# Query shifts carried by DMA instead of transposing products, and up products in three passes

## The edit

The turn steps, their PSUM bank and the shift steps go. T now has a place of its own for each unit, and after each reduce SyncE issues two DMAs of 128 x 2 elements (1 KB), each from a column pair of T straight into one row of Q; the score products wait for the DMAs' semaphores. Query tiles of the max products take every second query, so that the two maxima on one partition are neighbours in the row. The up products are split into high and low rounded parts: three fp32r passes instead of one float32 product, with the high part of the tokens made on ScalarE (uhi), the low part on GpSimd (ulo) and the low part of the weights on VectorE. n_hi and n_lo lie where cx was, so uhi waits for the last readers of cx. V is two tiles. All the lists of steps are new; normalise and hidden steps are shared otherwise between VectorE and GpSimd, and the fill steps (idle products) stand elsewhere and are 8 products more by the lists.

```diff
-TURNS = 2
+RING = 8
...
 POOL_ORDER = """
-expand mixdn mixup nmul.0.0 nmul.0.1 load wsplit nmul.1.0 nmul.1.1 hid.0.0 hid.0.1 hid.0.2 hid.0.4 hid.0.6
-hid.1.1 hid.1.2
+expand mixdn mixup nmul.0.0 load ulo.0 nmul.0.2 ulo.1 wsplit nmul.1.0 nmul.1.1 nmul.1.2 hid.0.0 hid.0.3 hid.0.4
+hid.0.6 hid.1.6
+"""
+SP_ORDER = """
+ld.0.1 ld.1.0 ld.0.0 ld.3.1 ld.1.1 ld.2.1 ld.3.0 ld.2.0 ld.5.0 ld.5.1 ld.4.0 ld.4.1 ld.6.0 ld.7.0 ld.6.1 ld.8.1
...
-        T = sb("T", [D, TURNS, 2, D])
+        T = sb("T", [D, UNITS, JOINT, 2], f32r)
...
-        w_up = sb("w_up", [D, BLK, D])
+        w_up_hi, w_up_lo = (sb(n, [D, BLK, D], f32r) for n in ("w_up_hi", "w_up_lo"))
...
+        def turned_waited(eng, U, i):
+
+            if fresh(eng, turned_in[i][U % RING], 32 * (U // RING + 1)):
+                eng.wait_ge(turned_in[i][U % RING], 32 * (U // RING + 1))
...
-                    q0 = b * SEQ + qt * D
+                    half = slice(b * SEQ + qt, (b + 1) * SEQ, 2)
...
-                        last = mm(two("max", U, i)[:, jj, qt * SEQ:(qt + 1) * SEQ], Q[rows, g, q0:q0 + D],
+                        last = mm(two("max", U, i)[:, jj, qt * SEQ:(qt + 1) * SEQ], Q[rows, g, half],
...
-            def turn(t):
-
-                take()
-                for U in reversed(TURN_UNITS[t]):
-                    for i in (1, 0):
-                        after(pe, "red", U, i)
...
-                for qt in range(2):
-                    for j in range(JOINT):
-                        rows = slice(32 * j, 32 * j + 32)
-                        last = mm(bank("turn", t)[rows, qt * D:(qt + 1) * D], T[:, t % TURNS, qt, rows], EYE)
-                give(last, "turn", t)
-
             def scores(U, i):
                 l, b, g = unit(U)
                 take()
-                after(pe, "shift", turned_with(U))
+                turned_waited(pe, U, i)
...
+            def three(to, w_high, w_low, high, low, start=True, stop=True):
+
+                mm(to, w_high, high, start=start, stop=False)
+                mm(to, w_high, low, start=False, stop=False)
+                return mm(to, w_low, high, start=False, stop=stop)
+
             def up(c, k):
                 take()
-                after(pe, "normed", norm(1, c))
+                after(pe, "ulo", c)
                 after(pe, "fwr", 3)
-                give(mm(bank("up", c, k), w_up[:, k, :], xn[:, chunk(c)]), "up", c, k)
+                give(three(bank("up", c, k), w_up_hi[:, k, :], w_up_lo[:, k, :], n_hi[:, :], n_lo[:, :]), "up", c, k)
...
+            def turn(U, i):
+
+                l, b, g = unit(U)
+                after(sp, "red", U, i)
+                if U >= RING:
+                    turned_waited(sp, U - RING, i)
+                for j in (2 * i, 2 * i + 1):
+                    sp.dma_start(Q[32 * j + g:32 * j + g + 1, g, queries(b)].bitcast(f32), T[:, U, j, :].bitcast(f32))\
+                        .then_inc(turned_in[i][U % RING], 16)
...
+            def low_rows(c):
+                after(pool, "uhi", c)
+                finish(nc.gpsimd.tensor_tensor(n_lo[:, :], xn[:, chunk(c)], n_hi[:, :].bitcast(f32), ALU.subtract),
+                       "ulo", c)
...
+            def high_rows(c):
+
+                after(act, "normed", norm(1, c))
...
+                finish(nc.scalar.activation(n_hi[:, :], xn[:, chunk(c)], ACT.Copy), "uhi", c)
...
-            def shift(t):
-
-                l, b, g = unit(TURN_UNITS[t][0])
-                n = len(TURN_UNITS[t])
-                dst = Q[:, g:g + n, queries(b)]
-                filled(dve, "turn", t)
-                finish(nc.vector.tensor_tensor(dst, bank("turn", t)[:, 0:SEQ].unsqueeze(1).broadcast_to([D, n, SEQ]),
-                                               dst.bitcast(f32), ALU.add), "shift", t)
```

More of the change, by code:

```diff
@@ L30 @@
 BANKS = 7
-TURNS = 2
 PUNITS = 3
+RING = 8
 SPREADS = 4
 BQ, BK, BO, BCON, BDOWN, BUP, ONES = 0, 2, 4, 6, 7, 8, 12
[L38 to L43, removed]
-PE_ORDER = """
-fill.7:0 centre.0:0 kproj.0.0:1 centre.1:2 avg.0:3 kproj.0.1:4 avg.1:5 fill.1:6 qproj.0.0:6 ksel.0.0.2:0
-ksel.0.1.3:3 fill.2:1 qsel.0.0.1:1 ksel.0.0.0:4 ksel.0.1.2:6 qsel.0.0.0:5 ksel.0.1.0:2 ksel.0.0.3:3
@@ new lines @@
+fill.7:0 centre.0:0 fill.2:1 avg.0:1 centre.1:2 kproj.0.0:3 fill.1:4 qproj.0.0:4 kproj.0.1:5 fill.2:6 avg.1:6
+ksel.0.0.0:0 qsel.0.0.0:1 ksel.0.0.1:4 qsel.0.0.2:2 ksel.0.1.2:3 ksel.0.1.1:5 ksel.0.0.3:6 max.0.0:01
+max.0.1:23 ksel.0.1.3:5 qsel.0.0.1:6 kproj.1.0:4 max.1.0:01 ksel.0.0.2:6 centre.2:5 max.1.1:23 ksel.0.1.0:6
+kproj.0.2:0 max.2.0:12 qproj.0.1:3 ksel.1.0.2:4 max.2.1:56 qsel.0.0.3:1 avg.2:2 qsel.0.1.0:3 max.3.0:45
+max.3.1:01 fill.3:6 max.4.0:34 sc.0.0:56 fill.2:2 sc.0.1:02 qsel.0.1.1:1 fw.1:5 max.4.1:34 sc.1.0:12
@@ new lines @@
+ksel.1.0.3:0 ksel.0.2.1:5 fill.3:6 max.5.0:12 qsel.0.1.3:6 ksel.0.2.0:3 max.5.1:45 ksel.1.0.1:0 qsel.0.1.2:6
+vproj.0:12 qproj.0.2:3 fw.2:0 sc.1.1:45 ksel.0.2.2:6 ksel.1.0.0:1 max.6.0:23 pv.0 max.6.1:01 sc.2.0:45
+qsel.0.2.0:2 sc.2.1:36 pv.1 max.7.0:01 sc.3.0:46 max.7.1:23 qsel.0.2.1:5 fw.0:4 sc.3.1:01 max.8.0:56 sc.4.0:23
+pv.2 max.8.1:01 sc.4.1:24 max.9.0:56 pv.3 sc.5.0:34 sc.5.1:01 qsel.0.2.2:2 max.9.1:56 qsel.0.2.3:0 max.10.0:23
+pv.4 ksel.0.2.3:4 max.10.1:56 sc.6.0:01 sc.6.1:23 fw.3:4 pv.5 sc.7.0:15 sc.7.1:06 max.11.0:23 pv.6 max.11.1:45
@@ new lines @@
+max.12.0:23 pv.7 max.12.1:01 sc.8.0:46 kproj.1.1:5 vproj.1:23 sc.8.1:04 out.0.0:1 sc.9.0:04 max.13.0:23
+fill.1:6 centre.3:6 max.13.1:01 sc.9.1:24 avg.3:3 sc.10.0:45 max.14.0:01 sc.10.1:26 pv.8 pv.9 max.14.1:01
+sc.11.0:23 sc.11.1:46 pv.10 ksel.1.1.2:5 max.15.0:01 sc.12.0:36 up.0.0:4 up.0.1:2 up.0.3:5 up.0.2:6 max.15.1:01
+pv.11 sc.12.1:34 sc.13.0:56 sc.13.1:01 down.0:2 sc.14.0:34 sc.14.1:05 sc.15.0:16 centre.5:2 pv.12 sc.15.1:03
+avg.5:4 pv.13 pv.14 pv.15 qproj.1.0:5 fill.4:2 qsel.1.0.2:2 qsel.1.0.0:6 qsel.1.0.1:3 ksel.1.1.0:1 qsel.1.0.3:0
@@ new lines @@
+out.0.1:4 ksel.1.1.1:5 max.16.0:01 centre.4:3 max.16.1:45 max.17.0:01 avg.4:6 max.17.1:45 fill.4:2 sc.16.0:23
+max.18.0:45 fill.5:6 max.18.1:01 max.19.0:23 up.1.0:6 up.1.2:4 max.19.1:01 up.1.3:5 max.20.0:23 up.1.1:6
+sc.16.1:01 ksel.1.1.3:5 max.20.1:23 down.1:4 sc.17.0:26 max.21.0:01 sc.17.1:35 centre.6:4 max.21.1:01 avg.6:6
+max.22.0:23 sc.18.0:05 pv.16 sc.18.1:14 max.22.1:23 sc.19.0:56 qproj.1.1:0 max.23.0:45 sc.19.1:23 pv.17
+sc.20.0:26 max.23.1:45 qsel.1.1.3:1 qsel.1.1.1:3 qsel.1.1.0:0 pv.18 sc.20.1:26 max.24.0:45 sc.21.0:03 fill.2:1
@@ new lines @@
+max.24.1:12 pv.19 sc.21.1:34 max.25.0:56 qsel.1.1.2:0 sc.22.0:12 pv.20 max.25.1:45 sc.22.1:06 sc.23.0:23
+max.26.0:01 max.26.1:45 pv.21 sc.23.1:36 max.27.0:01 pv.22 max.27.1:45 sc.24.0:26 pv.23 max.28.0:01 sc.24.1:36
+sc.25.0:24 fill.3:5 max.28.1:34 max.29.0:01 sc.25.1:25 pv.24 max.29.1:01 max.30.0:56 sc.26.0:34 out.1.0:2
+sc.26.1:01 sc.27.0:34 max.30.1:56 centre.7:2 sc.27.1:14 max.31.0:56 avg.7:3 pv.25 max.31.1:12 sc.28.0:04
+sc.28.1:56 pv.26 logits.0:3 sc.29.0:05 sc.29.1:14 sc.30.0:26 pv.27 gate.0.0:3 sc.30.1:15 sc.31.0:24 pv.28 pv.29
@@ new lines @@
+sc.31.1:06 comb.0:5 pv.30 pv.31 gate.0.1:4 gate.0.2:1 gup.0.2:2 gup.0.0:6 gate.0.3:0 gup.0.3:3 gup.0.1:4
+gate.0.4:5 gate.0.5:6 dn.0.0 dn.0.1 out.1.1:4 gate.0.6:1 gup.0.4:0 centre.8:2 gup.0.5:3 gate.0.7:5 avg.8:4
+dn.0.2 gup.0.6:0 gup.0.7:1 dn.0.3 dn.0.4 logits.1:6 gate.0.8:3 gate.1.0:2 dn.0.5 gup.1.0:4 gate.1.1:0 gup.1.1:6
+gate.1.2:5 dn.0.6 comb.1:1 dn.0.7 dn.0.8 gate.1.3:2 gup.1.3:3 gate.1.4:0 gate.1.5:6 gate.1.6:4 gate.1.7:2
+gup.1.2:5 gup.1.4:1 dn.1.0 dn.1.1 gup.1.5:3 dn.1.2 dn.1.3 gup.1.6:5 gup.1.7:6 dn.1.4 gate.1.8:0 dn.1.5 dn.1.6
@@ L79 @@
+dn.1.7 dn.1.8
 """
 DVE_ORDER = """
[L81 to L95, removed]
+xcopy.0 normed.0 qlo.0.0 xcopy.1 klo.0.0 klo.0.1 normed.1 kev.0.1.1 qev.0.0.2 kev.0.0.1 red.0.0 red.0.1 red.1.0
@@ new lines @@
+red.1.1 klo.1.0 red.2.0 qlo.0.1 red.2.1 klo.0.2 red.3.0 red.3.1 red.4.0 qev.0.1.1 fwr.1 red.4.1 red.5.0
+normed.2 red.5.1 qev.0.1.2 vev.0 qlo.0.2 fwr.2 red.6.0 red.6.1 qev.0.2.0 red.7.0 red.7.1 fwr.0 red.8.0 red.8.1
+red.9.0 qev.0.2.2 red.9.1 red.10.0 red.10.1 shuf.0.0 fwr.3 red.11.0 red.11.1 red.12.0 shuf.0.1 red.12.1
+nmul.0.1 vev.1 resid.0.0 red.13.0 klo.1.1 red.13.1 xcopy.3 red.14.0 normed.3 red.14.1 kev.1.1.2 red.15.0
+red.15.1 ocopy.0.2 ffnadd.0 xcopy.5 shuf.0.2 normed.5 ocopy.0.3 shuf.0.3 qlo.1.0 nmul.0.3 qev.1.0.1 kev.1.1.0
@@ new lines @@
+qev.1.0.0 resid.0.1 red.16.0 red.16.1 xcopy.4 red.17.1 normed.4 red.17.0 red.18.0 red.18.1 red.19.0 red.19.1
+red.20.0 red.20.1 ffnadd.1 red.21.0 red.21.1 xcopy.6 red.22.0 normed.6 red.22.1 red.23.0 qlo.1.1 red.23.1
+qev.1.1.0 qev.1.1.3 red.24.0 red.24.1 ocopy.1.0 red.25.0 shuf.1.0 red.25.1 red.26.0 red.26.1 red.27.0 red.27.1
+red.28.0 shuf.1.1 red.29.0 red.28.1 red.29.1 red.30.0 resid.1.0 red.30.1 xcopy.7 red.31.0 normed.7 red.31.1
+xl.0 routing.0 shuf.1.2 wcopy.0 ocopy.1.3 shuf.1.3 prod.0.0 nmul.1.3 prod.0.1 hid.0.1 prod.0.2 prod.0.3 hid.0.2
@@ L96 @@
+resid.1.1 prod.0.4 prod.0.5 xcopy.8 normed.8 hid.0.5 prod.0.6 xl.1 routing.1 prod.0.7 hid.0.7 prod.0.8 wcopy.1
```

(125 more changed lines are left out.)

64 lines of the change are left out of this document (4 added, 60 removed).

## The program it belongs to

```python
scores = jnp.einsum('bhqd,bhkd->bhqk', q, k) / jnp.sqrt(jnp.float32(dh))
attn = jax.nn.softmax(scores, axis=-1)
out = jnp.einsum('bhqk,bhkd->bhqd', attn, v)
...
h = jnp.einsum('bsd,dh->bsh', x, W_exp) + b_exp
h = butterfly(h, up_weights, D_HIDDEN)
h = jax.nn.gelu(h + up_bias, approximate=False)
```

## The kernel as it stood

| what | value |
|---|---|
| time, median of 2 runs | 210.01 us (209.61 to 210.41) |
| time of the profiled execution | 207.85 us |
| its span | 205.9 us |
| TensorE busy | 196.4 us (95%) |
| VectorE busy | 153.9 us (75%) |
| ScalarE busy | 145.5 us (71%) |
| GpSimd busy | 55.5 us (27%) |
| chain that ended last | TensorE 84%, VectorE 6%, ScalarE 5%, DMA 2%, issue 1% |
| granted TensorE clock | 1.00 |

### Its profile

The page is one execution under the profiler, slowest core; times in us unless marked ns, Lnnn a source line. Parts: engine busy times, 40 slices in busy tenths (PEclk is TensorE's granted clock), DMA queues, the critical chain, the costliest instruction groups (busy, mean ns, idle before and its releaser), DMA issues.

```text
span 205.9 us, 4286 instructions
## 1 busy us (share of the span) xinstructions
PE 196.4 (95%) x1722; PEld 110.4 (54%) x1727; DVE 153.9 (75%) x245; ACT 145.5 (71%) x261; POOL 55.5 (27%) x72
## 2 busy tenths in 40 slices
PE   7899899999999999987999999999999999999993
PEld 3464566564665544443444556564567755766640
DVE  0499889799896864179975989999775665795482
ACT  2756765979887999961895998987999946613230
POOL 7958930048046000068000000040000242300400
PEclk9999999999999999999999999999999999999999
DMA  5950000000005300000000000000000452004541
GB/s 157 370 202 3 0 0 5 2 3 0 3 0 194 140 0 0 0 5 0 0 0 3 0 5 0 3 0 3 0 5 6 136 193 82 0 6 145 174 143 51
DMA packets 6083, 10.50 MB, mean 51 GB/s; under 512 B 1152, under 2 KB 3120, under 8 KB 5936
## 3 DMA queue, kind: packets, MB, share of 16 engines
q1 hardware_dynamic: 4208, 5.90, 9.2%
q0 software_dynamic: 848, 3.53, 4.5%
q10 hardware_dynamic: 1008, 0.80, 1.2%
HBM read 9.64 MB, written 0.59 MB: 50 GB/s over the span
## 4 chain that ended last, share of the span: by engine, by line
PE 84%; DVE 6%; ACT 5%; DMA 2%; issue 1%; SPq 0%; DVEq 0%; ACTq 0%
PE PS L363 61%; PE OB L363 23%; DVE T L1010 3%; DMA x<-xT 2%; DVE attn L1040 1%; ACT P L867 1%; DVE k_lo L947 1%; ACT K L833 1%; ACT sq L843 1%; ACT sq L856 1%; ACT sq L859 1%; DVE x L1054 0%; DVE xn L998 0%; DVE sums L1034 0%; DVE Q L1019 0%
## 5 line engine op out<-in xcount | busy, mean ns | idle before, releaser
L1010 DVE TENSOR_REDUCE T<-PS 128x4 f32<-128x1024 f32 x64 | 76.7, 1219 | 5.1 <-PE PS L363 4.4
L867 ACT ACTIVATE P<-PS 128x512 f32<-128x512 f32 x128 | 68.1, 603 | 14.1 <-PE PS L363 13.4
L363 PE MATMUL OB<-P,V 128*32 128x256 f32 x512 | 33.4, 384 | 0.1
L363 PE MATMUL PS<-K,Q 32*128 32x256 f32 x256 | 28.2, 323 | 0.5 <-ACT sq L859 0.3
L363 PEld LDWEIGHTS PS<-K,Q 32*128 32x128 f32 x256 | 17.6, 183 | 17.1 <-ACT P L867 6.9
L363 PE MATMUL PS<-Q,K 32*128 32x256 f32 x256 | 25.6, 319 | 0.5 <-DVE Q L1019 0.3
L363 PEld LDWEIGHTS PS<-Q,K 32*128 32x128 f32 x256 | 16.5, 183 | 11.7 <-ACT P L867 5.0
L920 ACT ACTIVATE gate_t<-PS 128x512 f32<-128x512 f32 (+1 forms) x18 | 10.3, 596 | 16.1 <-DVE prod_t L1119 12.0
L779 POOL TENSOR_TENSOR hid_t<-spread,prod_t 128x512 f32<-128x512 f32 x7 | 9.2, 1321 | 46.1 <-DMA spread<-comb_out 37.0
L363 PEld LDWEIGHTS OB<-P,V 128*32 128x32 f32 x512 | 14.3, 109 | 10.6 <-ACT P L867 0.9
L767 POOL TENSOR_TENSOR attn<-o_raw,sums 128x512 f32<-128x512 f32 x4 | 5.1, 1280 | 44.9 <-ACT sums L886 44.8
(11 more groups left out here) (125 smaller groups left out, 320.9 us busy)
## 6 DMA issues: line engine op xcount, KB each, us to landing
spread<-comb_out SPq DMA_DIRECT2D x32, 128.0 KB, 3.0
w_gu<-gu POOLq DMA_DIRECT2D x1, 1024.0 KB, 6.0
w<-w2p POOLq DMA_DIRECT2D x1, 512.0 KB, 5.8
e_up<-eup POOLq DMA_DIRECT2D x1, 508.0 KB, 5.7
e_dn<-edn POOLq DMA_DIRECT2D x1, 508.0 KB, 6.0
w_exp<-wexp POOLq DMA_DIRECT2D x1, 258.0 KB, 6.0
x<-xT SPq DMA_DIRECT2D x2, 128.0 KB, 3.4
cx<-ctxT SPq DMA_DIRECT2D x2, 128.0 KB, 3.9
```

The costliest lines, as they stand in the source:

```text
L363: return nc.tensor.matmul(out, lhsT, rhs, start=start, stop=stop)
L867: finish(nc.scalar.activation(P[:, (JOINT * U + j) % (JOINT * PUNITS), :, :].rearrange("p k q -> p (k q)"), PS[:, FILLED["sc", U, j // 2][ ...
L1010: finish(nc.vector.tensor_reduce(dst, two("max", U, i).rearrange("p j (t s) -> p j t s", t=2), AX.X, ALU.max, negate=True), "red", U, i)
```

## On the chip

The edit cost 0.92% of the run time.

The changed kernel takes 211.5 us (210.9 to 213.2 us) where the kernel before takes about 209.7 us: the ratio is 1.0092, with a 95% interval of 1.0057 to 1.0127. The change, forecast to gain 6.5 us, made the kernel a little slower, by 1.8 us.

The account below looks back on a forecast made before the run. The prediction took TensorE to bound the kernel (busy 95% of the span, 84% of the chain): 210 - 8 (TensorE) + 2.5 (exposed latency), with 1 us for what VectorE gives back, about 203.5 us, range 197.5 to 209.5.

Parts of the forecast that it names:

- the three to four units by which the maxima run ahead: Attention stages: this lead hides some 3 us from reduce to scores, except at the start of each layer's attention.
- 2.5 us exposed: Latency left unhidden: 1 us at each layer's attention start, plus the low part on GpSimd; +2.5 us together.
- The forecast's way to the other side: 8-byte pieces make all 128 DMAs slow, 5 us and more; scores wait in every unit; 214 us; slower by over 2%: 0.13.
- 8 us off TensorE: Net on TensorE: 7.5 us of transposing steps and 1.3 us of up products go, 1 us of idle products returns.
- a transposing step at 0.45 us: TensorE: 17 transposing steps go, estimated at about 0.45 us each of their own time, 7.5 us in all.
- the forecast had 1.3: TensorE: 8 up products, three-pass at 0.70 us in place of float32 at 0.86 us, save 1.3 us.
- the one for what comes back: TensorE: up to 8 more idle products of some 0.2 us each, mostly where it would wait anyway; +1 us.
- the forecast charged 1 us: Start of each layer's attention: the latency of the moves of maxima is not hidden there; 1 us each.
- The 11.1 us of shifts: VectorE loses 17 shifts, 11.1 us of work and 5.3 us of waiting, and gains almost nothing.
- The 1 us that the forecast gave for this: 1 us off the time for what VectorE gives back, its maxima being ready earlier in the attention stages.

## Afterwards

### Why the prediction was wrong

**The direction: a transfer that the forecast did not look at.** The forecast said that the way of a maximum to its row of Q, two issues on SyncE and a DMA of 1.6 to 3.0 us, is hidden by the three to four units by which the maxima run ahead, and left 2.5 us exposed in all. The time of the DMA is right (2.0 us is the median of the 128 moves) and the hiding too, except at one place. In the middle of the first layer's attention GpSimd loads 1.7 MB of expert weights; while that runs the moves of maxima land in 5.7 us, the longest of all in 8.4. TensorE then stood still for 3.6 us, and its granted clock averaged 0.72 in the 6 us after. Moving that load to the pause between the layers, and nothing else, took the changed kernel from 211.3 to 205.9 us; the kernel before took 208.8 us on the same chip. So 5.4 us, more than the whole loss of 1.8 us, hang on this one collision. It is the main cause of the measured outcome.

The 5.4 us are not all wait. Followed step by step against the kernel with the load moved, TensorE falls back by 3.7 us at the gap and by 1.1 us in the low clock behind it; the remaining 0.6 us lie before the gap and in the last stage and were not explained.

The lead that was to hide the move was there, and was spent before the move was issued. TensorE stood still for maxima that had been ready at 46.3 us, 15.7 us before it wanted them at 62.0. SyncE issues moves in the order of its own list, and in it the moves of later units stood in front, one of them waiting for a reduce that ended at 52.3 us; so the second of the two moves that were needed went out at 58.3 us and landed at 65.5. Even with the load moved they land only 0.9 us before TensorE wants them. The forecast counted the lead from the reduce; it had to be counted from the issue. Whether another order of SyncE's list would have spared the gap with the load in its place was not tried.

That the move and the load are issued by different engines does not keep them apart. The Trainium skill, in "DMA: Bandwidth & Descriptors", section "Issuing engines are not separate DMA queues", says that DMAs started by different engines run on the same 16 DMA engines and interleave there; the trace agrees that they are not apart, with 5.7 us beside the load against 2.0 us away from it. How the load delays a move inside the DMA engines the traces do not tell. With the 1 MB part of the load cut into four DMAs of which each waits for the last, and the rest of it moved to the pause, the moves landed in 2.6 us beside it, 3.8 at most.

The forecast's way to the other side was that pieces of 8 bytes make each of the 128 moves slow, 5 us and more, and the time 214 us. The pieces were not slow by themselves; beside another transfer they were. The page of the kernel before had the warning: its DMA row has two slices of 5 and 3 tenths, with 194 and 140 GB/s, in the middle of attention, where until then no step waited for a DMA.

**The size: TensorE did not lose 8 us.** With the collision away the kernel takes 206 us: 2.9 us less than the kernel before on that chip, where the forecast had 6.5. The forecast took 8 us off TensorE; its busy time went from 196.4 to 193.4 us, by 3.0 (some 4 by estimate, since five idle products lack their record in the trace before). What goes was not put too high. The forecast put a transposing step at 0.45 us, 7.5 us in all, without a row for that number; in the trace of the kernel before such a step mostly holds TensorE for 0.55 to 0.57 us up to the start of the next product, 9.7 us for all 17 (start us, us, what):

```profile
66.66 0.62 PE L363 MATMUL PS<-cst,T 128*32 128x128 f32 x16
67.21 1.13 PE L363 MATMUL PS<-sq,cst 128*128 128x512 f32 x2
```

An up product takes 0.69 us in three passes, from its start to the start of the next, in place of 0.91 us, so 1.8 us go there where the forecast had 1.3. The term that failed is the one for what comes back: the forecast had 1 us, and it was about 8. Counted in the same way, from each product's start to the start of the next, the score and max products hold TensorE for 40.3 us in place of 35.8, of which the forecast had nothing although the diff changes them; the idle products hold it for 11.5 us in place of 8.3 (about 1 us of this is the five missing records), and the experts' second products for 13.0 us in place of 11.4. Waits shorter than a product's own record are within these figures.

For the score and max products the diff changes two things: the stationary tile of the max products takes every second query, and the new lists pair the products otherwise. The traces tell them apart in part. In the kernel before four of these products start together (within 40 ns) 54 times, with the load moved 36 times, so that they need 227 starts in place of 208. Where two pairs of max products follow each other directly, they start 229 ns apart in place of 222, which agrees with the 191 ns of a weight load in place of 183; over 128 pairs that is an estimate of 0.9 us. So the larger part of the 4.5 us is put down to the order, and not to the stride. No run changed either alone.

**What does not explain the rest.** In the second layer's attention the changed kernel, its load moved, gains nothing on the kernel before: from the start of the 65th exponential to the end of the last it takes 55.2 us in place of 55.1. I held first VectorE's reduces, then ScalarE's exponentials to pace it. Halving the 32 reduces of that layer took 16 us of work from VectorE and left the time at 205.6 us; the same in the kernel before gave a ratio of 1.0029. Halving its 64 exponentials took 12 us from ScalarE and left 206.0 us. Both fell. That TensorE's list paces it is what remains, with the products that came back as the reason for it, and was not shown by a run of its own.

**The last stage.** The first copy of the routing weights to DRAM is issued 4.8 us earlier than in the kernel before when the load is moved (152.86 against 157.70 us), the second 2.2 us earlier (181.64 against 183.83), and the end comes 1.8 us earlier. So 3 us of the lead are lost there, of which the forecast had nothing. Two of the experts' 32 three-pass products more than before lie behind that copy (31 against 29), 1.4 us at 0.7 us each. And TensorE waits 1.2 us for two hidden tiles, where it waited for none before. One of these waits is behind the first copy, whose readers are issued 2.95 us after it in place of 1.60. These two terms are 2.6 of the 3 us. No run took this stage apart; its order is new too.

**What held.** The latency of the moves is hidden almost everywhere. The first score product starts 0.9 us later than before (22.99 against 22.09 us, with the load moved), where the forecast charged 1 us. Between the last exponential of the first layer and the first of the second lie 14.6 us in place of 13.7, near the 1 us charged there too; that the latency of the moves is the reason is not shown. The 11.1 us of shifts left VectorE, but its work fell by about 5 us only (153.9 to 149.0 us, with the load moved), since it took over other steps. The 1 us that the forecast gave for this is shown by no run: in the second layer 16 us less work on VectorE gained nothing.

### What to carry to other kernels

When a step is moved from a compute engine to a DMA, look in the page for every other transfer that runs in the same stretch, whoever issues it: a load that cost nothing before can become a wait of TensorE as soon as something small and urgent runs beside it. Put bulk loads where no urgent move is on its way, before judging the new path; here one word in a list was worth 5.4 us. Count the lead of such a move from its issue and not from when its data are ready, since the issuing engine has a list of its own. And count what the new form does to the work that stays (the layout of an operand, the pairing of products, the fillers), not only what it removes.

### What the runs showed of the hardware

A DMA of 1 KB, from 128 partitions of 8 bytes each into one row, lands in 2.0 us (median of 128), against 2.9 us for one of 128 KB; with the load moved the slowest of the 128 took 3.5 us. Beside 1.7 MB from another queue the same move took up to 8.4 us. A stand of TensorE of 3.6 us was followed by a granted clock of 0.72 in the next 6 us, which cost 1.1 us more. The wait of 2.8 us in the profiled execution with the load in pieces was followed by 6 us at a clock of 1.00; two other executions of that kernel had a lower mean clock (0.991), and no trace shows where.
